# Four-layer transformer kernel: maximum and scaling of the FP8 rounding step on ScalarE, with a reordered seam between attention and quantised FFN

### Which function is being tuned?

```python
def _mx_dequant(t):                       # blocks of 32 along the last dimension
    blocks = t.reshape(rows, feat // 32, 32)
    scales = jnp.maximum(jnp.max(jnp.abs(blocks), axis=-1) / 448.0, 1e-30)
    q = (blocks / scales[..., None]).astype(jnp.float8_e4m3fn).astype(jnp.float32)
    return (q * scales[..., None]).reshape(rows, feat)

def _L1_ffn_ref(x, gate_w, up_w, down_w):  # gate_w, up_w: 1024 x 256, down_w: 256 x 1024
    gate = _mx_dequant(x) @ _mx_dequant(gate_w).T
    up = _mx_dequant(x) @ _mx_dequant(up_w).T
    h = jax.nn.silu(gate) * up
    return _mx_dequant(h) @ _mx_dequant(down_w).T

x = x + _L1_xattn_ref(_layernorm(x), ctx_1024, mask, Wq, Wk, Wv, Wo)
x = x + _L1_ffn_ref(_layernorm(x), gate_w, up_w, down_w)
```

### What was edited?

In the quantised FFN's chunks VectorE's last pass of the rounding's front (maximum with 2^-6, times FP8_ROUND) is left out. ScalarE makes it in two passes in place: Relu(FP8_ROUND * v - least), then Identity plus least. It stands in ScalarE's order where `steps_above` stands below. GpSimd waits for it. In the layernorm of this phase VectorE also rounds the first half, which GpSimd did, and ScalarE and VectorE do their first gate work of the FFN inside the layernorm. In the attention, softmax scaling comes ahead of a weight split on GpSimd, the copies of the values are made by bank (four of 512 columns instead of two of 1,024), and the transposes of the seventh weight chunk move behind the last head.

```diff
+        def quant_scaled(dve, step, src, ta, tb, s):
+            blocks, over = scaled(ta, s[:, 2])
+            step(dve.tensor_tensor(blocks, src.rearrange("p (n c) -> p n c", c=32), over, ALU.mult))
+            return dve.tensor_scalar(tb.bitcast(I32), ta.bitcast(I32), 0x7F800000, None, ALU.bitwise_and)
...
 # GpSimd, quantised FFN
-                    pool.wait_ge(qg_f, m + 1)
+                    pool.wait_ge(qg_e, m + 1)
...
-                    pool.wait_ge(h_fr, 1)
-                    quant_round(pool, chain(pool, h_2), *hq_tmp[0], qs[:, 0]).then_inc(h_rd, 1)
...
 # GpSimd, attention head
+                    norm(g)
                     if o and not first:
                         split_o(g + 1, 1 - s)
-                    norm(g)
...
 # ScalarE, quantised FFN
+                def steps_above(c, u):
+                    act.wait_ge(qg_f, 2 * c + u + 1)
+                    tb = q_sets[c % 2][1][:, u, :]
+                    act.activation(tb, tb, ACT.Relu, scale=FP8_ROUND, bias=col[:, 7:8]).then_inc(qg_p, 1)
+                    act.wait_ge(qg_p, 2 * c + u + 1)
+                    act.activation(tb, tb, ACT.Identity, bias=col[:, 1:2]).then_inc(qg_e, 1)
...
-                layernorm(p, mx, meanwhile=lambda u: w13_split(0, 0, 0, True) if u == 0 else None)
+                layernorm(p, mx, meanwhile=lambda u: w13_split(0, 0, 0, True) if u == 0 else None,
+                          then=lambda u: silu(0, 0) if mx and u == 0 else None)
...
-                        silu(c, 0)
+                        if c:
+                            silu(c, 0)
                         silu(c, 1)
                         if c:
                             g_split(c - 1, 0, c == 1)
                         if c + 1 < n:
                             w13_split(c + 1, (c + 1) % 2, 0, c == 0)
+                        steps_above(c, 0)
                         if c:
                             g_split(c - 1, 1, c == 1)
                         w2_split(c, c % 2, 0, c < 2)
+                        steps_above(c, 1)
...
 # ScalarE, attention head (VectorE's low parts alike)
-                    for u in range(2):
-                        act.wait_ge(l_av, 2 * g + u + 1)
+                    for x in range(4):
+                        act.wait_ge(l_av, 4 * g + x + 1)
                         act.activation(
-                            lo_hi_t[:, :, half(u)].rearrange("p h (b t) -> p b h t", b=4),
-                            PS[:, 4 + 2 * u:6 + 2 * u, :].rearrange("p a (b h t) -> p (a b) h t", b=2, h=2),
+                            lo_hi_t[:, :, quarter(x)].rearrange("p h (b t) -> p b h t", b=2),
+                            PS[:, 4 + x, :].rearrange("p (b h t) -> p b h t", b=2, h=2),
                             ACT.Copy).then_inc(l_ohi, 1)
...
 # TensorE, attention head: one wait for each bank
-                        if not first:
-                            pe.wait_ge(l_olo, 2 * g - 1 + u)
                         for b in range(4):
+                            if b % 2 == 0 and not first:
+                                pe.wait_ge(l_olo, 4 * g - 3 + 2 * u + b // 2)
...
 # VectorE, layernorm of the quantised FFN
+                        if u == 1:
+                            normed_lo(0)
                         src = h_tok[:, NT * u:NT * u + NT, :].rearrange("p t d -> p (t d)")
                         block_scales(dve, link, src, qs[:, u])
                         quant_blocks(dve, link, src, *hq_tmp[u], qs[:, u]).then_inc(h_fr, 1)
+                        dve.wait_ge(h_fr, u + 1)
+                        quant_round(dve, link, *hq_tmp[u], qs[:, u]).then_inc((h_rd, h_q)[u], 1)
                 if between:
                     between()
                 if mx:
-                    normed_lo(0)
-                    dve.wait_ge(h_fr, 2)
-                    quant_round(dve, link, *hq_tmp[1], qs[:, 1]).then_inc(h_q, 1)
                     normed_lo(1)
...
 # VectorE, quantised FFN
-                    quant_blocks(dve, link, tb[:, u, :], ta[:, u, :], tb[:, u, :], qs_by[:, 2 * (c % 2) + u]
+                    quant_scaled(dve, link, tb[:, u, :], ta[:, u, :], tb[:, u, :], qs_by[:, 2 * (c % 2) + u]
                                  ).then_inc(qg_f, 1)
...
+                def first_gate():
+                    gate_tok(0, 0)
+                    scales_tok(0, 0)
...
-                layernorm(p, mx)
+                layernorm(p, mx, between=first_gate if mx else None)
...
 # VectorE, attention
-                    if not first:
+                    if not first and not last:
                         mx_end(g - 1, 1 - s)
...
-                mx_end(G2 - 1, 1)
+                mx_end(G2 - 2, 0)
                 for u in range(2):
+                    if u == 1:
+                        mx_end(G2 - 1, 1)
                     dve.wait_ge(l_out, 15 + u)
```

More of the change, by code:

```diff
@@ L54 @@
 FP8_ROUND = 1.5 * 2.0 ** 20
+FP8_LEAST = FP8_ROUND * 2.0 ** -6
 FFN_CHUNKS = [20, 8, 8, 25]
@@ L224, in build @@
             sem(n) for n in ("ln_xT", "ln_st", "ln_mv", "ln_sd", "ln_rs", "ln_sh", "ln_h", "ln_h2", "ln_hT"))
-        h_fr, h_2, h_rd = sem("h_fr"), sem("h_2"), sem("h_rd")
+        h_fr, h_rd = sem("h_fr"), sem("h_rd")
         h_q, h_hi, h_lo = sem("h_q"), sem("h_hi"), sem("h_lo")
@@ L248, in build @@
         qw_t = sem("qw_t")
-        qg_f, qg_2, qg_r = sem("qg_f"), sem("qg_2"), sem("qg_r")
+        qg_f, qg_p, qg_e, qg_2, qg_r = sem("qg_f"), sem("qg_p"), sem("qg_e"), sem("qg_2"), sem("qg_r")
         lw_in = [sem("lw_in0"), sem("lw_in1")]
@@ L263, in half, with quarter @@
             return slice(u * H, (u + 1) * H)
+        def quarter(x):
+            return slice(x * 2 * S, (x + 1) * 2 * S)
         def wait_x(eng, p, u):
@@ L1374, in out @@
                     for u in range(2):
-                        pe.wait_ge(l_olo, 2 * g + u + 1)
+                        pe.wait_ge(l_olo, 4 * g + 2 * u + 2)
                         for m in range(KC):
@@ L1418, in head @@
                                            lp_t[:, u, b].rearrange("p h k -> p (h k)"), start=True, stop=True)
-                        mm.then_inc(l_av, 1)
+                            if b % 2 == 1:
+                                mm.then_inc(l_av, 1)
                 qkv(0, 0, first=True)
@@ L1756, in g_rest @@
                                       ALU.subtract).then_inc(g_lo, 1)
-                layernorm(p, mx)
+                def first_gate():
+                    gate_tok(0, 0)
+                    scales_tok(0, 0)
+                layernorm(p, mx, between=first_gate if mx else None)
                 if mx:
                     for c in range(n):
-                        gate_tok(c, 0)
-                        scales_tok(c, 0)
+                        if c:
+                            gate_tok(c, 0)
+                            scales_tok(c, 0)
                         gate_tok(c, 1)
@@ L1863, in head @@
                     mx_front(g, s, i)
-                    for u in range(2):
-                        dve.wait_ge(l_ohi, 2 * g + u + 1)
+                    for x in range(4):
+                        dve.wait_ge(l_ohi, 4 * g + x + 1)
                         dve.tensor_tensor(
-                            lo_lo_t[:, :, half(u)].rearrange("p h (b t) -> p b h t", b=4),
-                            PS[:, 4 + 2 * u:6 + 2 * u, :].rearrange("p a (b h t) -> p (a b) h t", b=2, h=2),
-                            f32(lo_hi_t[:, :, half(u)]).rearrange("p h (b t) -> p b h t", b=4),
+                            lo_lo_t[:, :, quarter(x)].rearrange("p h (b t) -> p b h t", b=2),
+                            PS[:, 4 + x, :].rearrange("p (b h t) -> p b h t", b=2, h=2),
+                            f32(lo_hi_t[:, :, quarter(x)]).rearrange("p h (b t) -> p b h t", b=2),
                             ALU.subtract).then_inc(l_olo, 1)
@@ L1944, in laid_out @@
     cols[:, 6] = LN_EPS
+    cols[:, 1], cols[:, 7] = FP8_LEAST, -FP8_LEAST
     cols[96:100, 8:12] = -np.eye(4)
```

### What does the profiler show before the change?

How to read it: one execution, slowest core, us unless ns; L and a number is a source line. 1 busy time by engine, 2 the same in 40 slices (tenths; PEclk the granted TensorE clock), 3 DMA queues, 4 the chain that set the end, 5 groups by cost and what they waited for, 6 DMA issues and landing times.

```text
span 1286.6 us, 19489 instructions
## 1 busy us (share of the span) xinstructions
PE 1126.5 (88%) x7164; PEld 905.4 (70%) x7164; DVE 705.0 (55%) x1156; ACT 569.3 (44%) x1032; POOL 662.7 (52%) x453
## 2 busy tenths in 40 slices
PE   3799989999789999965887699989879989999997
PEld 3577758888677888754775567767657766888886
DVE  3566543333458787787896655544546564233323
ACT  4367543333344344322222457643346754333333
POOL 1577224666334445433787567414267722666664
PEclk8899989999989999986898999989999999999999
DMA  3740013444201110010000550031073011333332
GB/s 94 197 132 2 19 43 86 115 114 114 90 21 44 55 33 33 13 37 0 1 1 1 151 162 16 2 95 41 17 205 108 2 34 48 115 108 106 107 107 78
DMA packets 42025, 88.32 MB, mean 69 GB/s; under 512 B 6976, under 2 KB 14144, under 8 KB 41696
## 3 DMA queue, kind: packets, MB, share of 16 engines
q1 hardware_dynamic: 41952, 87.33, 23.4%
HBM read 73.55 MB, written 13.76 MB: 68 GB/s over the span
## 4 chain that ended last, share of the span: by engine, by line
PE 72%; DVE 15%; POOL 5%; ACT 4%; issue 2%; DMA 0%; POOLq 0%; SPq 0%; DVEq 0%; ACTq 0%
PE PS L371 16%; PE PS L373 15%; PE PS L372 15%; PE PS L1129 7%; PE PS L1142 4%; PE PS L1112 3%; PE PS L1394 2%; PE PS L1150 2%; PE PS L1120 2%; DVE AF L340 1%; POOL AR L538 1%; POOL AF L523 1%; PE PS L1367 1%; DVE AR L1755 1%; DVE AF L341 1%
## 5 line engine op out<-in xcount | busy, mean ns | idle before, releaser
L371 PE MATMUL PS<-h_hi_t,AR 128*128 128x512 f32 x560 | 223.9, 400 | 18.0 <-ACT AF L767 11.7
L372 PE MATMUL PS<-h_lo_t,AR 128*128 128x512 f32 x560 | 221.3, 395 | 0.0
L373 PE MATMUL PS<-h_hi_t,AR 128*128 128x512 f32 x560 | 221.0, 395 | 0.0
L574 POOL TENSOR_TENSOR AR<-AF,AR 128x256 fp32r<-128x256 f32 (+1 forms) x122 | 129.2, 1060 | 177.3 <-ACT AR L839 145.7
L1732 DVE TENSOR_TENSOR AF<-AF,PS 128x512 f32<-128x512 f32 x98 | 67.4, 688 | 268.4 <-ACT AF L854 267.9
L538 POOL TENSOR_TENSOR AR<-AF,col 96x1024 fp32r<-96x1024 f32 x96 | 184.3, 1921 | 54.4 <-PE PS L1129 54.4
L581 POOL TENSOR_TENSOR AF<-AF 128x512 f32<-128x512 f32 x78 | 129.7, 1663 | 133.9 <-DVE AF L1732 124.2
L854 ACT ACTIVATE AF<-PS 128x512 f32<-128x512 f32 x106 | 63.6, 600 | 256.1 <-PE PS L373 256.1
L1595 DVE TENSOR_REDUCE AF<-PS 128x8 f32<-128x1024 f32 x96 | 117.5, 1224 | 88.2 <-PE PS L1112 88.1
L371 PEld LDWEIGHTS PS<-h_hi_t,AR 128*128 128x128 f32 x560 | 107.1, 191 | 44.5 <-ACT AF L767 13.0
L371 PE MATMUL PS<-AR 128*128 128x512 f32 x308 | 127.4, 414 | 7.6 <-POOL AR L574 4.9
(11 more groups left out here) (214 smaller groups left out, 2076.0 us busy)
## 6 DMA issues: line engine op xcount, KB each, us to landing
AF<-in_ffn_w SPq DMA_DIRECT2D x53, 256.0 KB, 4.1
AF<-cw_tab SPq DMA_DIRECT2D x52, 256.0 KB, 3.9
turned<-AF SPq DMA_DIRECT2D x24, 512.0 KB, 4.8
AF<-turned SPq DMA_DIRECT2D x36, 256.0 KB, 4.4
AR<-turned SPq DMA_DIRECT2D x36, 256.0 KB, 4.5
AF<-in_ffn_w SPq DMA_DIRECT2D x53, 128.0 KB, 2.0
AF<-in_gqa_w SPq DMA_DIRECT2D x8, 640.0 KB, 4.7
AF<-in_ffn_w SPq DMA_DIRECT2D x8, 384.0 KB, 3.1
```

The costliest lines, as they stand in the source:

```text
L371: pe.matmul(dst, wh, mh, start=start and i == 0, stop=False)
L372: pe.matmul(dst, wh, ml, start=False, stop=False)
L373: last = pe.matmul(dst, wl, mh, start=False, stop=stop and i == len(sides) - 1)
L574: pool.tensor_tensor(w_lo_t[:, s, part], src, f32(w_hi_t[:, s, part]), ALU.subtract).then_inc(lo, 1)
```

### How fast was the old version?

| | us |
|---|---|
| median of 3 runs | 1287.02 |
| lowest and highest | 1284.42, 1289.56 |
| profiled execution, its own time | 1288.41 |
| its span | 1286.6 |
| TensorE busy | 1126.5 (88%) |
| VectorE busy | 705.0 (55%) |
| GpSimd busy | 662.7 (52%) |
| ScalarE busy | 569.3 (44%) |

### What did the forecast say?

VectorE was taken to set the pace in the quantised FFN, in a ring with TensorE and GpSimd. Sum: 1287 + 16 (FFN) - 5 (attention) - 3 (residual add) + 4 (layernorm) = 1299 us, 80% range 1284 to 1312.

### Did it help?

Run time went up by 2.5%.

| | before | after |
|---|---|---|
| median of the timed runs, us | 1288.29 | 1320.43 |
| lowest and highest, us | 1284.42, 1290.41 | 1318.76, 1322.80 |
| ratio, 95% interval | | 1.0252 [1.0232, 1.0272] |
| profiled execution: its own time, its span, us | 1288.41, 1286.6 | 1322.80, 1321.0 |
| residual add at the attention's end done, us of the span | 571.38 | 566.98 |

The kernel became 32 us slower, 2.5%. The two residual rows are the ends of VectorE's adds into X; they cut the span where the change begins and ends. Ahead of the first nothing is lost, 4.4 us are won. The quantised FFN takes 37.2 us more. Behind it 1.6 us more pass up to the end.

What follows compares the result with a forecast made beforehand.

Steps and rivals of the forecast that it cites:

- Two gaps of VectorE: Quantised FFN: VectorE idles about 1.98 us after each masking pass, before 0.38 and 0.80 us; 2.8 us more per chunk.
- Less contention gives perhaps 0.5 back: Quantised FFN: less contention of VectorE with GpSimd returns perhaps 0.5 us a chunk, leaving 2.3 us more a chunk.
- First and last chunks partly spared, about +16 us: Whole quantised FFN: 2.3 us more a chunk, first and last chunks partly spared, makes about +16 us.
- Attention -5: Attention: TensorE's wait for the low parts, 8.3 us in seven heads, mostly goes with quarter copies; -5 us.
- residual add -3: Attention's end: moved transposes and copies of the last head bring the residual add forward by about 3 us.
- Layernorm +4: Layernorm: three 1.22 us rounding passes precede VectorE's second-half statistics, then VectorE waits for the first half's high part; about +4 us.
- The strongest way to the other side: Quantised FFN: ScalarE's pairs run while VectorE waits anyway; each chunk sheds 1.2 us, ending near 1270 us.

### Why the direction was right and the size less than half

The main cause is ScalarE's order. With the pair of ScalarE passes alone undone and all the rest of the change kept, the kernel took 1288.58 us, 1.0003 of the kernel before; with the pair in, 1320.43 us, 1.0252. With the two passes kept and only moved in ScalarE's order, behind the silu and the high-part copy that VectorE waits for, it took 1296.85 us. In the traces, the quantised FFN (the time between the two residual adds) takes 137.4 us before the change and 174.6 after, of which the pair makes 32.2 us; the other order gives 22.2 of them back.

- **Two gaps of VectorE, forecast 2.8 us a chunk: right.** The prediction said that silu and high-part copy would stand behind the passes and that VectorE would idle about 1.98 us after each masking pass. It idled 2.03 us after each, where the gaps had been 0.38 and 0.80 us: 1.65 + 1.23 = 2.88 us more a chunk. A pass took 0.72 us where 0.62 us of a plain copy was taken. The Trainium skill, "ScalarE: Activation LUTs", section "What ACT_TABLE_LOAD costs", gives for an ACTIVATE with a per-partition bias about 280 ns + 0.833 ns a column; that comes to 0.71 us at 512 columns as an estimate, and the trace agrees with 0.72.
- **"Less contention gives perhaps 0.5 back", so 2.3 us a chunk: this step failed.** A chunk took 4.71 us more (12.17 to 16.88). Nothing came back: VectorE's stretches between the waits grew by 0.19 us. Its second masking pass did get shorter (1.16 to 0.83 us), but a scale operation on 16 columns went from 0.17 to 0.77 and 0.92 us, because it now fell under GpSimd's work (rows in the last section).
- **TensorE's clock, absent from the sum: 1.65 us a chunk.** With VectorE waiting, TensorE stood idle 3.74 us ahead of the transposes (1.21 us before), its granted clock over the chunk fell from 1.00 to 0.80 (a mix of the levels 2.4 and 1.2 GHz), and the down product's matmuls started 0.43 us apart instead of 0.23. That product stands between the gate product and the high-part copy that VectorE needs next. When TensorE repeated 18 matmuls a chunk in the idle time, the clock was 1.00, the matmuls started 0.23 us apart again and a chunk took 15.28 us. The Trainium skill, "TensorE: Matmul & The Clock Gate", says under "What's actually happening" that the slow state is the default and activity releases it, and under "Wait — 56ns, not 53.3ns?" that 512-column matmuls start 426.7 ns apart at 1.2 GHz and 215.7 ns at 2.4 GHz; the trace agrees at the lower level with 0.43 us, and has 0.23 us at the upper one.
- **"First and last chunks partly spared, about +16 us": failed with it, and one wait was missed.** The pair costs 32.2 us. In the last chunk ScalarE also copies 2,304 columns of the next phase's weights (2.1 us). Before, that copy stood ahead of a silu with time to spare; now VectorE waits for it, 4.04 instead of 2.03 us.
- **Attention -5 and residual add -3: half of it.** The prediction took 5 us off for a shorter wait of TensorE in the attention and 3 us for an earlier residual add. The wait of TensorE for the low parts went from 8.3 to 4.4 us, and one of the attention's four-microsecond waits, for GpSimd's softmax scaling in the last head, stayed at 4.0 us. The residual add was done 4.4 us earlier in all, 4.8 us counted from the attention's start, not 8.
- **Layernorm +4: right, 4.9 us.** With the pair undone the FFN still took 142.37 us against 137.44. VectorE's 3.7 us of rounding for the first half and its wait of 2.71 us for the high part stand ahead of the second half, whose gate product came at 604.20 instead of 603.19 us though the residual add was 4.4 us early.
- **The strongest way to the other side, that ScalarE would work while VectorE waited anyway and the time end near 1270 us:** this did not happen. Even with the better order the four steady chunks looked at took 12.88 to 14.44 us against 12.17 before. In the shortest of them TensorE waited 2.41 us for GpSimd's rounding ahead of its second transposes, where it had waited 1.15 us before the change.

The sum missed by 21 us. In the profiled executions, which lie 2 us further apart than the medians, the parts are about 16 us in the FFN's chunks, 4 to 5 in the attention and layernorm together, and 1.6 us behind the FFN, whose cause stays open.

### What carries over to other kernels?

Work moved to an idle engine must be placed in that engine's order, not only in its free time: everything behind it that another engine waits for moves back by its length, here by two passes of 0.72 us, twice a chunk. Write the new order down and ask for each following instruction who waits for it. When a ring of engines is made slower by a wait, cost the stretches that TensorE runs right after its longer idle time at the lower clock: here that was 1.65 of 4.71 us a chunk.

### What did the runs show of the hardware?

A VectorE operation on 16 columns, 0.17 us alone, can last until GpSimd's running operation ends. After the change, in two places of one chunk:

```profile
661.63 1.27 POOL L374 TENSOR_TENSOR AF<-AF 128x512 f32<-128x512 f32 x1
662.17 0.77 DVE L338 TENSOR_SCALAR AF<-AF 128x16 f32<-128x16 f32 x1
...
671.75 1.29 POOL L374 TENSOR_TENSOR AF<-AF 128x512 f32<-128x512 f32 x1
672.15 0.92 DVE L338 TENSOR_SCALAR AF<-AF 128x16 f32<-128x16 f32 x1
```

GpSimd's operations end at 662.90 and 673.04, VectorE's at 662.94 and 673.07. Over the chunks this operation took 0.76 us in the mean, 0.23 us before. In 13 of 15 cases after the change GpSimd was at work when it ran, and it ended 0.03 us behind GpSimd's operation; in the two others it took 0.17 us. The Trainium skill, "GPSIMD Engine Reference", section "8. Key points", says that GpSimd shares its SBUF interfaces with VectorE and contends with some of VectorE's instructions; these rows agree, and show that GpSimd's operation, and not the length of VectorE's, then set the time.

A faster FFN can be followed by a slower start of the next phase. The ten microseconds from 41.2 us behind the FFN's last residual add, for the kernel after the change and for the one in which TensorE was kept busy:

```profile
782.80:792.80 10.00, 9.70 (x98) 7.41 (x97) 5.32 (x7) 4.46 (x10) 6.39 (x4) 1.00 0.37 89
```

```profile
775.80:785.80 10.00, 10.00 (x66) 7.59 (x65) 3.19 (x4) 2.62 (x6) 3.96 (x3) 0.66 0.39 93
```

The granted clock there was 1.00 in one and 0.66 in the other, on the same code, and the second got through 66 matmuls where the first made 98. The medians of the two kernels lie 3.9 us apart, their two traces 3.4 us. Why the clock rose later stays open.
